# Attention output with features on partitions by 64x32 tiles, with probabilities normalised before their transposes

### What does this kernel compute?

```python
qkv = (x @ w_qkv).reshape(b, n, 3, H, hd).transpose(2, 0, 3, 1, 4)     # H = 8, hd = 32, n = 64
q, k, v = (qkv[0], qkv[1], qkv[2])
attn = jnp.einsum('bhnd,bhmd->bhnm', q, k) * scale
attn = jnp.where(attn_mask[None, None] == 0, -jnp.inf, attn)
attn = jax.nn.softmax(attn, axis=-1)
o = jnp.einsum('bhnm,bhmd->bhnd', attn, v).transpose(0, 2, 1, 3).reshape(b, n, d)
o = o @ w_proj + b_proj
ln = (o - mu) * jax.lax.rsqrt(var + LN_EPS) * ln_gamma + ln_beta       # mu, var over the features of o
return o + ln
```

### What does the change do?

The probabilities are normalised before they are transposed: VectorE sums the rows and takes reciprocals, GpSimd multiplies (`weigh`). `attend` takes v as the stationary operand (64 rows, 32 columns) and the transposed probabilities as the moving one, so that its output has features on partitions, in pair0 alone. `split_o` makes the high and low halves of it, which `project` reads. The tensors vbd and o_tok, the stage `divide` and the transposes of o_tok (`turn_c` with n = 0) with their split are gone. The order table is made anew for all pieces of all engines.

```diff
 ORDER = [
...
-    ("B", "softmax", 0, (0, 1125, 1051, 0)), ("B", "softmax", 1, (0, 1187, 1128, 0)),
-    ("B", "turn_probs", 0, (1160, 1229, 0, 0)), ("B", "attend", 0, (1220, 0, 0, 0)),
-    ("B", "divide", 0, (0, 0, 1333, 0)), ("C", "turn_c", 0, (400, 458, 487, 0)),
-    ("C", "project", 0, (460, 0, 538, 769)), ("C", "residual2", 0, (0, 0, 615, 0)),
...
+    ("B", "stats_y", 0, (0, 0, 800, 1200)), ("B", "turn_probs", 0, (1163, 1375, 0, 0)),
+    ("B", "softmax", 0, (0, 1250, 1050, 0)), ("B", "attend", 0, (1204, 0, 0, 0)),
+    ("B", "softmax", 1, (0, 1270, 1075, 0)), ("B", "split_o", 0, (0, 1500, 1425, 0)),
+    ("B", "weigh", 0, (0, 0, 1150, 1533)), ("B", "weigh", 1, (0, 0, 1200, 1600)),
+    ("C", "project", 0, (448, 0, 600, 933)), ("C", "residual2", 0, (0, 0, 650, 0)),
...
 # GpSimd
-            nc.gpsimd.memset(vbd[:, :, :, :, :, :], 0.0).then_inc(p_vbd0.s, 1)
...
+            def weigh(g, n):
+                pool.wait_ge(rinv_ready.s, rinv_ready.at(g, n + 1))
+                for r in range(2 * n, 2 * n + 2):
+                    nc.gpsimd.tensor_tensor(probs[:, r, :, :], probs[:, r, :, :],
+                                            rinv[:, r * T * H:(r + 1) * T * H].unsqueeze(2).to_broadcast([P, T * H, N]),
+                                            ALU.mult).then_inc(prob_ready.s, 1)
...
 # TensorE
             def turn_y(g, n):
                 if n == 0 and not first(g):
-                    pe.wait_ge(o_ready.s, o_ready.at(g - 1, T))
+                    pe.wait_ge(oTl_ready.s, oTl_ready.at(g - 1, H))
...
             def turn_c(g, n):
-                if n == 0 and not first(g):
+                if not first(g):
                     pe.wait_ge(elu_ready.s, elu_ready.at(g - 1, 2))
-                turn(g, n, (o_tok, y3)[n], (o_ready, ln_out[2])[n], 0, psC, cT_ready)
+                turn(g, n, y3, ln_out[2], 0, psC, cT_ready)
...
             def turn_probs(g, n):
                 for r in range(R):
-                    pe.wait_ge(exp_ready.s, exp_ready.at(g, r + 1))
+                    pe.wait_ge(prob_ready.s, prob_ready.at(g, r + 1))
...
             def attend(g, n):
                 pe.wait_ge(probT_copied.s, probT_copied.at(g, R))
-                for t in range(T):
-                    for r in range(R):
-                        for b in range(2):
-                            last = nc.tensor.matmul(
-                                psB[b * N:(b + 1) * N, t, r * H * (HD + 1):(r + 1) * H * (HD + 1)],
-                                probsT[:, r, t * P + b * N:t * P + (b + 1) * N],
-                                vbd[:, t, b, r, :, :].rearrange("p f d -> p (f d)"), start=True, stop=True)
+                pe.sem_inc(passed_pe.s, 1)
+                for t in range(T):
+                    for b in range(2):
+                        cols = slice(t * P + b * N, t * P + (b + 1) * N)
+                        for r in range(R):
+                            for f in range(H):
+                                rows = slice(f * N, (f + 1) * N)
+                                last = nc.tensor.matmul(pair0[r * HD:(r + 1) * HD, f, cols], vT[rows, t, b, r, :],
+                                                        probsT[rows, r, cols], start=True, stop=True)
                 last.then_inc(heads_ready.s, 1)
 
             def project(g, n):
+                if not first(g):
+                    pe.wait_ge(elu_ready.s, elu_ready.at(g - 1, 2))
                 for t in range(T):
-                    last = token3(tok(psC)[:, t, :], t, cTh, cTl, wph, wpl, slice(0, D), splitC(g, 0))
+                    last = token3(tok(psC)[:, t, :], t, oTh, oTl, wph, wpl, slice(0, D), (oTh_ready, oTl_ready, g, 0))
...
 # ScalarE (product_v)
-                        nc.scalar.copy(vbd[f * N:(f + 1) * N, :, b, :, f, 0:HD], src).then_inc(v2_copied.s, 1)
+                        nc.scalar.copy(vT[f * N:(f + 1) * N, :, b, :, :], src).then_inc(v2_copied.s, 1)
...
+            def split_o(g, n):
+                act.wait_ge(heads_ready.s, heads_ready.at(g, 1))
+                if not first(g):
+                    act.wait_ge(proj_ready.s, proj_ready.at(g - 1, 2))
+                for f in range(H):
+                    nc.scalar.copy(oTh[:, f, :], pair0[:, f, :]).then_inc(oTh_ready.s, 1)
...
 # VectorE
-            def divide(g, n):
-                dve.wait_ge(heads_ready.s, heads_ready.at(g, 1))
-                heads = psB[:, :, 0:R * H * (HD + 1)].rearrange("p t (r f c) -> p t r f c", r=R, f=H)
-                nc.vector.reciprocal(rsum[:, :, :, :], heads[:, :, :, :, HD]).then_inc(rsum_ready.s, 1)
-                dve.wait_ge(rsum_ready.s, rsum_ready.at(g, 1))
+            def weigh(g, n):
+                own = slice(2 * n * T * H, (2 * n + 2) * T * H)
+                for r in range(2 * n, 2 * n + 2):
+                    dve.wait_ge(exp_ready.s, exp_ready.at(g, r + 1))
+                    nc.vector.tensor_reduce(rsum[:, r * T * H:(r + 1) * T * H], probs[:, r, :, :], AX.X, ALU.add
+                                            ).then_inc(rsum_ready.s, 1)
+                dve.wait_ge(rsum_ready.s, rsum_ready.at(g, 2 * n + 2))
                 if not first(g):
-                    dve.wait_ge(cT_ready.s, cT_ready.at(g - 1, H))
-                for t in range(T):
-                    TT(o_tok[:, t, :].rearrange("p (f r d) -> p r f d", f=H, r=R), heads[:, t, :, :, 0:HD],
-                       rsum[:, t, :, :].unsqueeze(3).to_broadcast([P, R, H, HD]), ALU.mult).then_inc(o_ready.s, 1)
+                    dve.wait_ge(prob_ready.s, prob_ready.at(g - 1, R))
+                nc.vector.reciprocal(rinv[:, own], rsum[:, own]).then_inc(rinv_ready.s, 1)
+
+            def split_o(g, n):
+                for f in range(H):
+                    dve.wait_ge(oTh_ready.s, oTh_ready.at(g, f + 1))
+                    TT(oTl[:, f, :], pair0[:, f, :], f32(oTh[:, f, :]), ALU.subtract).then_inc(oTl_ready.s, 1)
```

More of the change, by code:

```diff
@@ L156, in gnn_kernel @@
         norm2, rnorm = sb("norm2", [P, T]), sb("rnorm", [P, T])
-        vbd = sb("vbd", [P, T, 2, R, H, HD + 1])
+        vT = sb("vT", [P, T, 2, R, HD])
         probs = sb("probs", [P, R, T * H, N])
@@ L160, in gnn_kernel @@
         smax = sb("smax", [P, R * T * H])
-        rsum = sb("rsum", [P, T, R, H])
-        o_tok = sb("o_tok", [P, T, D])
+        rsum, rinv = sb("rsum", [P, R * T * H]), sb("rinv", [P, R * T * H])
+        oTh, oTl = sb("oTh", [P, H, GT], F32R), sb("oTl", [P, H, GT], F32R)
         y3, y4, pre = (sb(n, [P, T, D]) for n in ("y3", "y4", "pre"))
@@ L197, in gnn_kernel @@
         p_adj0 = sig("p_adj0")
-        p_vbd0 = sig("p_vbd0")
         p_was0, p_outer0 = sig("p_was0"), sig("p_outer0")
@@ L238, in gnn_kernel @@
         yT_ready, yTh_ready, yTl_ready = (sig(n, 2 * H) for n in ("yT_ready", "yTh_ready", "yTl_ready"))
-        cT_ready, cTh_ready, cTl_ready = (sig(n, 2 * H) for n in ("cT_ready", "cTh_ready", "cTl_ready"))
+        cT_ready, cTh_ready, cTl_ready = (sig(n, H) for n in ("cT_ready", "cTh_ready", "cTl_ready"))
         tT_ready, tT_copied, yT_whole = (sig(n, H) for n in ("tT_ready", "tT_copied", "yT_whole"))
@@ L249, in gnn_kernel @@
         probT_ready, probT_copied = sig("probT_ready", R), sig("probT_copied", R)
-        heads_ready, rsum_ready, o_ready = sig("heads_ready", 1), sig("rsum_ready", 1), sig("o_ready", T)
+        rsum_ready, rinv_ready, prob_ready = sig("rsum_ready", R), sig("rinv_ready", 2), sig("prob_ready", R)
+        heads_ready, oTh_ready, oTl_ready = sig("heads_ready", 1), sig("oTh_ready", H), sig("oTl_ready", H)
         proj_ready, o2_ready = sig("proj_ready", 2), sig("o2_ready", 2)
@@ L371, in _ @@
             nc.gpsimd.memset(minus_half[:, :], -0.5)
-            nc.gpsimd.memset(ones_col[:, :], 1.0)
-            nc.gpsimd.memset(vbd[:, :, :, :, :, :], 0.0).then_inc(p_vbd0.s, 1)
[L376 to L380, removed]
+            nc.gpsimd.memset(ones_col[:, :], 1.0).then_inc(p_done_pool.s, 1)
             pool.wait_ge(p_done_pool.s, 1)
@@ L434, in _ @@
             whole_program(pool, 3, dict(gate_r=gate_r, stats_x=stats_x, stats_y=stats_y, stats=stats, mix1=mix1, product_q=product_q,
-                                     project=project, elu=elu))
+                                     weigh=weigh, project=project, elu=elu))
         @block.tensor
@@ L617, in turn_c, with splitC @@
             def turn_c(g, n):
-                if n == 0 and not first(g):
+                if not first(g):
                     pe.wait_ge(elu_ready.s, elu_ready.at(g - 1, 2))
-                turn(g, n, (o_tok, y3)[n], (o_ready, ln_out[2])[n], 0, psC, cT_ready)
-            def splitC(g, n):
-                return cTh_ready, cTl_ready, g, n * H
+                turn(g, n, y3, ln_out[2], 0, psC, cT_ready)
+            def splitC(g):
+                return cTh_ready, cTl_ready, g, 0
             def split(g, n):
@@ L739, in products_s @@
             def products_s(g, n):
-                pe.wait_ge(cTl_ready.s, cTl_ready.at(g, H + 1))
```

(11 more changed lines are left out.)

### What did one profiled run look like?

The page is one execution under the profiler, slowest core; times in us unless marked ns, Lnnn a source line. Parts: engine busy times, 40 slices in busy tenths (PEclk is TensorE's granted clock), DMA queues, the critical chain, the costliest instruction groups (busy, mean ns, idle before and its releaser), DMA issues.

```text
span 1527.2 us, 30198 instructions
## 1 busy us (share of the span) xinstructions
PE 1442.5 (94%) x11725; PEld 1240.5 (81%) x11725; DVE 1070.5 (70%) x2423; ACT 924.0 (60%) x1696; POOL 392.8 (26%) x373
## 2 busy tenths in 40 slices
PE   7889999999999999999999999999999999998744
PEld 6778788888888888888888888888888888887643
DVE  4455668778686877868687786868778686868462
ACT  4455565666666666676666666666666666665422
POOL 4102222403232230423223041323214132321211
PEclk9899999999999999999999999999999999998875
DMA  4000000000010000001000000100000010000000
GB/s 164 1 28 1 29 1 16 29 15 29 1 41 0 14 27 14 27 0 41 0 14 27 14 27 0 41 0 14 27 14 27 0 41 0 27 0 1 15 15 14
DMA packets 29338, 30.41 MB, mean 20 GB/s; under 512 B 1808, under 2 KB 28176, under 8 KB 29296
## 3 DMA queue, kind: packets, MB, share of 16 engines
q1 hardware_dynamic: 28672, 29.43, 6.0%
q0 software_dynamic: 624, 0.40, 0.1%
HBM read 21.44 MB, written 8.39 MB: 20 GB/s over the span
## 4 chain that ended last, share of the span: by engine, by line
PE 86%; DVE 6%; issue 2%; ACT 1%; POOL 1%; DVEq 0%; ACTq 0%; POOLq 0%
PE psA L505 42%; PE psB L505 9%; PE psC L520 7%; PE psB L520 6%; PE psA L545 5%; PE psA L596 2%; PE psB L606 2%; PE psB L663 2%; PE psC L772 2%; PE psC L606 2%; PE psB L717 2%; PE psB L706 2%; PE psC L505 1%; DVE h_tok L1103 1%; PE psB L648 1%
## 5 line engine op out<-in xcount | busy, mean ns | idle before, releaser
L387 POOL TENSOR_TENSOR hl<-tr,hh 128x512 fp32r<-128x512 f32 x96 | 128.6, 1359 | 379.2 <-ACT hh L858 379.2
L846 ACT COPY tz<-psA 128x512 f32<-128x512 f32 x96 | 56.4, 587 | 123.3 <-PE psA L505 123.3
L1073 DVE SCALAR_TENSOR_TENSOR tr<-tr,h 128x512 f32<-128x512 f32 x96 | 84.3, 889 | 55.2 <-ACT tr L854 55.2
L1068 DVE TENSOR_TENSOR al<-psA,ah 128x512 fp32r<-128x512 f32 x96 | 63.6, 688 | 72.5 <-ACT ah L841 72.2
L854 ACT ACTIVATE tr<-psA,bias_r 128x512 f32<-128x512 f32 x96 | 66.2, 689 | 70.6 <-PE psA L505 70.6
L1060 DVE TENSOR_TENSOR hl<-h,hh 128x512 fp32r<-128x512 f32 x96 | 63.3, 689 | 58.2 <-ACT hh L836 56.8
L1085 DVE TENSOR_TENSOR th<-th,h 128x512 f32<-128x512 f32 x96 | 65.9, 687 | 53.7 <-ACT th L869 53.7
L394 POOL TENSOR_TENSOR ln_rsA<-ln_veA,minus_half 128x4 f32<-128x4 f32 x16 | 16.3, 1021 | 315.0 <-DVE ln_nmA L1121 315.0
L869 ACT ACTIVATE th<-psA,bias_h 128x512 f32<-128x512 f32 x96 | 64.4, 687 | 48.7 <-PE psA L505 47.2
L505 PE MATMUL psA<-hh,u3h 128*128 128x512 f32 x192 | 81.5, 425 | 1.4 <-DVE al L1068 1.4
L1079 DVE TENSOR_TENSOR tz<-psA,tz 128x512 f32<-128x512 f32 x96 | 65.0, 688 | 23.9 <-PE psA L505 23.9
(11 more groups left out here) (241 smaller groups left out, 4598.9 us busy)
## 6 DMA issues: line engine op xcount, KB each, us to landing
x_in<-in_x_dram SPq DMA_DIRECT2D x16, 512.0 KB, 4.2
x_res<-in_x_dram SPq DMA_DIRECT2D x16, 512.0 KB, 3.6
out_dram<-y SPq DMA_DIRECT2D x16, 512.0 KB, 3.1
probs<-in_L_gnn_w_w_dram SPq DMA_DIRECT2D x2, 512.0 KB, 6.1
y<-in_L_gnn_w_qkv_dram SPq DMA_DIRECT2D x2, 384.0 KB, 10.2
probsT<-in_L_gnn_u_w_dram SPq DMA_DIRECT2D x2, 256.0 KB, 6.6
probsT<-in_L_gnn_w_w_dram SPq DMA_DIRECT2D x1, 512.0 KB, 8.3
pre<-in_L_gnn_Wv_dram SPq DMA_DIRECT2D x1, 256.0 KB, 8.6
```

What stands on the lines that cost most here:

```text
L387: nc.gpsimd.tensor_tensor(rhl[:, f, :], rh[:, f, :], rhh[:, f, :].bitcast(F32), ALU.subtract).then_inc(rhl_ready.s, 1)
L1068: TT(al[:, f, :], psA[:, f, :], f32(ah[:, f, :]), ALU.subtract).then_inc(al_ready.s, 1)
L1073: nc.vector.scalar_tensor_tensor(out=rh[:, f, :], in0=tr[:, f, :], scalar=1.0, in1=h[:, f, :], op0=ALU.add, op1=ALU.mult).then_inc(rh_read ...
```

### What were the times without the change?

| | before |
|---|---|
| median of 3 runs | 1527.27 us (1526.5 to 1527.98) |
| profiled execution: its own time | 1529.09 us |
| profiled execution: span | 1527.2 us |
| granted TensorE clock, mean | 0.97 |
| TensorE matmul busy | 1442.5 us (94%), 11725 instructions |
| TensorE weight load busy | 1240.5 us (81%) |
| VectorE busy | 1070.5 us (70%) |
| ScalarE busy | 924.0 us (60%) |
| GpSimd busy | 392.8 us (26%) |

### Did it help?

Change in run time: +0.37%.

| | before | after |
|---|---|---|
| median | 1526.88 us (1524.57 to 1527.98, 6 runs) | 1531.59 us (1530.34 to 1535.78, 6 runs) |
| profiled execution: its own time | 1529.09 us | 1531.09 us |
| profiled execution: span | 1527.2 us | 1529.3 us |
| TensorE matmul busy | 1442.5 us | 1414.6 us |
| VectorE busy | 1070.5 us | 1096.0 us |

The changed kernel is slower by a little: the ratio is 1.0037, with a 95% interval of 1.0022 to 1.0052. TensorE has 27.9 us less to do and the kernel gains nothing from it.

A forecast was written before the change was run, and what follows sets the result against it. The prediction took TensorE to set the pace in the steady state. From 1527.3 us it took 25 us off TensorE and added 3 us in the last group, giving 1505 us, held between 1495 and 1520 us.

The forecast's parts named there:

- What TensorE gives up: Steady state, 16 groups: what the change takes off TensorE counts in full, 25 us in sum.
- The sum: TensorE's savings over the kernel: o_tok transposes 17.3 us, attend 5 us, waiting 3 us, together 25 us.
- 5 us for attend: Attend: 2048 matmuls of 64x32 tiles replace 1024 taking 34.8 us; 5 of 7.6 us counted, scores' 27.2 us as model.
- 3 us for a wait: Ahead of the o_tok transposes: 3 us of 4.6 us waiting saved, as project gets a wait for the split halves.
- The way to slower: Attend: 64x32 tiles overlap only like the first mixing's 64x64 tiles, attend 62 us, kernel about 1537 us; slower 0.09.
- in the steady state the five gate stages between scores and probability transposes cover them: Steady groups: gate stages hide the added row sums, 2.7 us, and GpSimd product, 5.4 us per group.
- its own 5.4 us per group: GpSimd product of the normalisation: four times a group, each like the existing 1359 ns product.
- The order: counted as nothing: New order table: might move start and end by a few microseconds either way; nothing counted.
- the forecast gain: Whole kernel: 25 us saved less 3 us added, from 1527.3 to 1505 us; chance of faster 0.85.
- The end: counted as 3 us longer: Last group: nothing covers the added work; chain grows some 3 us net of the divide and transposes that leave.

### Why was the prediction wrong?

**The main cause.** The change takes 28.4 us off TensorE (transposes of o_tok 17.3 us; attend from 34.8 to 23.7 us) and puts about as much waiting in their place. In every group TensorE waits 1.4 us for h, the state of stream A's gated layer, which it transposes, and 0.78 us for att_bd, the attention matrix of the last layer; before, it waited for hardly anything. A group takes 88.25 us, against 88.2 us before. The wait for h comes from the added normalisation: with GpSimd's product narrowed to one column the kernel takes 1509.5 us (ratio to the kernel before 0.9897, interval 0.9874 to 0.9919), without VectorE's row sums 1517.1 us, and without both 1509.4 us, where the changed kernel takes 1531.6 us. Taking away the product removes all of the 1.4 us, taking away the sums 1.1 us: the wait needs both.

**What TensorE gives up: right in the steady groups.** The sum counted 17.3 us for the transposes, 5 us for attend and 3 us for a wait. Attend gave 11.1 us. The wait did not go: the 4.6 us ahead of the transposes of o_tok are gone, but TensorE now waits 2.8 and 3.3 us, once each, for the low half of the attention output. With the product narrowed a group takes 86.6 us, 1.6 us less than before, which in 16 groups is the 25 us of the sum. The whole kernel gains less by it, 15 us (1509.5 us against 1524.3 us in the same series), and 17 us without product and row sums (1509.4 against 1526.4 us). A later start is 5 us of the difference (the first mixing of the last layer, `mix3`, begins at 261.2 us in the kernel with the narrowed product, at 256.4 us before); the rest is open.

**The way to slower was not the one that came.** It had the 64x32 tiles overlap badly and attend take 62 us. They took 23.7 us, 11.6 ns for each of 2048 matmuls; the scores, as many matmuls of as many columns, take 25.5 us.
**The step that failed: "in the steady state the five gate stages between scores and probability transposes cover them"**, said of the row sums and the GpSimd product. They do cover the probabilities: their transposes never wait in the steady groups. But VectorE goes through its pieces in the order of the table, and the row sums stand ahead of the update of h, which the transposes of h wait for: 1.4 us in every group. Two numbers were misread. The busy share of VectorE, 77 us in 100, was taken as room; between the scores and the transposes of h it has next to none. And the sums and the product were set against the length of the gate stages, not against the one operand that is due first behind them.

**The term that was missing: the product slows VectorE.** The prediction gave the GpSimd product its own 5.4 us per group and nothing else. VectorE's operations on two SBUF operands that start while it runs take 1.6 to 2.5 times as long: 1.34 and 1.42 us for the two operations that make h (`th<-tz,th`, `h<-th,h`), against 0.69 us each, and 1.09 and 0.69 us for a product and a subtraction on the last layer's logits, against 0.43 and 0.42 us. The operation ahead of them, `th<-th,h`, started 0.16 us before the product and took 0.63 us, as it does with the product narrowed. The maximum of the same logits, which reads one operand, takes 0.42 us under the product and 0.42 us in the kernel before. The stretching ahead of h is some 2.3 us in a group, the row sums and reciprocals some 3.0 us; the wait that they make is 1.4 us. The Trainium skill, SBUF — State Buffer, section Who interferes with whom, says that a VectorE instruction with two SBUF inputs contends with a GpSimd instruction that reads SBUF, and that one with at most one SBUF input, outside the two-port modes, does not. The trace agrees in which operations stretch: `th<-tz,th` (1.34 us against 0.69 us) and `e<-e,adj` (1.09 us against 0.43 us) do, that maximum does not.

The kernel before shows the same stretching, and the term could have been read there. Operations of one size with two SBUF operands have two durations:

```profile
L1073 DVE SCALAR_TENSOR_TENSOR tr<-tr,h 128x512 f32<-128x512 f32 x96 | 84.3, 889 | 55.2 <-ACT tr L854 55.2
L1088 DVE SCALAR_TENSOR_TENSOR th<-tz,th 128x512 f32<-128x512 f32 x96 | 66.5, 692 | 10.0
```

Two of the 96 in the first line take 2.77 us together (from 792.77 us on), while GpSimd runs two additions (791.87 to 794.99 us).

**A gain that exposed another chain.** The wait for att_bd was 0.16 us and is 0.78 us, 0.61 us in the kernel with the narrowed product. Between the transposes of h and those of att_bd TensorE has attend and the transposes of x, while VectorE works from h to att_bd. Attend shrank from 2.10 to 1.48 us per group, and the wait grew by as much. The kernel before in the new order, with attend still at 2.10 us, does not wait for att_bd in the steady groups, which fits. That this is cause and effect is argued from the timeline; no run tested it alone.

**The order: counted as nothing, and by itself nothing.** The kernel before in the new order takes 1525.2 us, ratio 1.0003 (0.9993 to 1.0014): 0.8 us less per group, and a start that is 7 us later (first scores at 149.3 us, 142.3 us before). Together with the change it is no side matter: the changed kernel in the old order takes 1583.4 us, ratio 1.0376. In the order that it was given, the change hides much of its added work. With the five pieces that prepare the weights put back to their old place, which brings the old start back, the kernel takes 1530.2 us (ratio 1.0022, interval 1.0013 to 1.0032), so the start's share of the loss is not settled. No run put the row sums behind the update of h, so whether another order would bring the forecast gain is open.

**The end: counted as 3 us longer, and not longer.** From the first matmul of the last group's scores to the last instruction is 78.1 us before and 78.6 us after. From the fourteenth `mix3` to the last instruction it is 125.8 us before (from 1401.36 us on) and 120.7 us after (from 1408.62 us on), so the end became 5 us shorter, while the first `mix3` begins 5.8 us later (262.13 against 256.38 us): the two nearly cancel. These are single executions, and the profiled one before (1529.09 us) lies above all six measured runs (1524.57 to 1527.98 us), so that a few us of this are not settled.

### What carries over to other kernels?

When work moves from the engine that sets the pace to idle ones, look in the timeline for the operand that is due first behind the new work in each engine's queue, and count the gaps ahead of that operand, not the busy share. A GpSimd operation can cost its neighbours too: lay it beside VectorE operations that read a single SBUF operand, and away from a chain that the pacing engine waits for. Where a trace shows operations of one size with two durations (889 and 692 ns here), see what ran beside the long ones. A stage that gets shorter also hides less, so check which chain it was covering.

### What did the runs show of the hardware?

Under a GpSimd product on SBUF operands, VectorE's `scalar_tensor_tensor` of 128x512 with two SBUF operands took 1346 and 1419 ns at most, against a shortest of 691 ns; a reduction of 128x256 under the same product kept its 0.42 us. With the product narrowed to one column none of them took more than 695 ns.

In the changed kernel in the old order TensorE was busy for 1.92 of 4.6 us around its waits; after that the granted clock averaged 0.53 over 3.5 us, that is mostly the lower of its two levels of 1.2 and 2.4 GHz, and attend took 2.05 us instead of 1.48 us. The same came back in the groups after it, at 0.54 to 0.55. In the new order TensorE waits 1.4 and 0.78 us in the same place and the granted clock stayed at 1.00 between 700 and 800 us.
